# Moving a node tile's products, its norm and the spilled gate units ahead of the last groups of a period

## The chip, the cores and the metric

The kernel runs on one core of one Trainium2 chip. The metric is the device time of one execution in microseconds (us), taken as the median of several runs. A profile comes from one further execution. TensorE is called PE in the rows (PEld is its weight load), VectorE DVE, ScalarE ACT, GpSimd POOL and SyncE SP.

## The reference

A graph network of two layers on 2500 nodes of width 256 and 80,000 edges that are sorted by their target node. `_layernorm` has no gain and no bias.

```
# layer 0: relational graph convolution with 4 bases, 8 relations
W   = einsum('rb,bio->rio', comp, basis)
out = segment_sum((x @ W[r])[src, etype], dst) + x @ loop_weight + bias
x   = layernorm(x + out)
# layer 1: gated message passing
ei   = concat([x[src], edge_attr])                 # 256 + 64 wide
core = relu(ei @ W1 + b1) @ W2 + b2
gate = sigmoid(ei @ Wg + bg)
out  = layernorm(segment_sum(gate * core, dst) + x) * gamma + beta
x    = layernorm(x + out)
```

## The kernel before, in words

**Edges.** The 80,000 edges are 625 tiles of 128. Five tiles are a group, so there are 125 groups. Layer 0 works by groups. Layer 1 works by chunks of two tiles (313) and by bodies of 20 tiles ("quads").

**Layer 0.** For each group, POOL gathers five tiles of rows of `x` by `src` (`gather_x`, L504) into one of `RING0 = 5` places of `x_rows`. DVE makes the weighted one-hot matrix `whot` (L1124 to L1157). PE multiplies rows and `whot` into a bank (L832, 10 products, each recorded as two), and DVE adds the bank to the running sums `sumT0` at the group's window of nodes (`add`, L1168). PE may start a group when four of its tiles are there, and waits once more for the fifth.

**Node tiles.** The 20 tiles of 125 nodes are finished while groups go on. For node tile n: ACT copies its sums to `stage` (`begin`, L567). PE multiplies bias, `x` and the loop weight into bank 0 (`mix_x`, L767 to L772), then adds eight basis products (`mix_sums`, L783, in two halves of four). DVE takes mean and variance (`variance0`, L1255, L1258), ACT the root (L577), DVE the norm (`norm0`, L1262, L1266). PE turns the result (`turn_x1`, L799), ACT copies it (`x1T`, L581), PE multiplies it by the first-layer weights of layer 1 (`table`, L808), DVE adds the bias (`table_s`, L1280), and ACT's queue stores it as rows of `node_table` (L588, L589). That table is what layer 1 gathers. The last node tile, 19, needs the sum of the last group; it reads `sumT0` in place. While DVE takes its norm, PE runs eight filler products (`keep_warm`, L792).

**Order.** Everything is written out by hand. A period is 25 groups (`PERIOD`), and in one period four node tiles are finished. `periods` calls `time(u, i)` for place u of period i. `node0_at(u, i, lag)` gives the node tile that is due `lag` groups after its sums are complete. Before the change PE does `mix_sums` half 0 at lag 1, half 1 at lag 2, and turn, table and the next tile's `mix_x` at lag 4. DVE does the variance at lag 3, norm and beta at lag 4, `table_s` at lag 5. Behind the last period `DRAIN0 = 12` more places finish node tile 19. POOL and SP run by rounds of five groups.

**Spilled units.** A part of the gates' edge products (edge attributes by Wg) doesn't fit in the banks during layer 1, so it is computed during layer 0: 150 units of two tiles. SP loads a unit's edge attributes (`load_spilled`, L417) five places after its due place, PE multiplies two places after it (`spilled_gates`, L819, 2 products of each tile, four records for a unit), DVE copies (`spill`, L1238), and SP stores to `edge_gates` seven places after it (L422). SP's counts run ahead of PE's, because a `src_slot` load for a group is issued when the group five earlier has been gathered. Before, `SPILL_UNITS` gives two units to each of the first three places of every five.

**Between the layers.** SP waits for the last mix, loads the first edges (`edge_f`, L448), a group's `src` (L452) and five blocks of the stored gates (`z_s`, L458, 256 KB each). POOL waits until the whole `node_table` is stored, and then gathers its rows of 2 KB (L520). A chunk of layer 1 needs two gathered tiles.

**Layer 1.** For each chunk PE turns gathered rows (L982), multiplies the edges (L964 to L971), and does the second product in three parts (L996 to L998). A spilled chunk (places 1, 3, 5, 7, 9 of ten) takes its gate products from `z_s`.

Of the kernel before, what the change touches and what calls it, by code (L numbers as in the profile page):

```python
# [15 lines left out]
QUAD = 4  # L16
RING0 = 5
PERIOD = 25
# [7 lines left out]
SPILLED = (1, 3, 5, 7, 9)  # L26
SPILL_UNITS = ((0, 1), (2, 3), (4, 5), (), ())
PRE_BANKS = (0, 1, 2, 0, 1, 2, 0, 1, 2, 1)


def build(nc, x, xT, src, dst, etype, edge_T, edge_spilled_T, basis, comp, loop_w, bias0,
          W1, b1, W2, b2, Wg, bg, gamma, beta, out):
    N, D = x.shape
    G = src.shape[0]
# [4 lines left out]
    NT = N // NODE_TILE  # L39
    PAIRS = G // 2  # L40
    QUADS = G // QUAD
# [5 lines left out]
    KB = C * NB  # L47
    PER_ROUND = sum(len(unit) for unit in SPILL_UNITS)
    SPILLS = PER_ROUND * (G // RING0)
    SPILLED_QUADS = SPILLS // len(SPILLED)  # L50
    assert SPILLED_QUADS * len(SPILLED) == SPILLS and SPILLED_QUADS == QUADS - 1 and PER_ROUND % 2 == 0
    assert G % QUAD == 1 and NT * NODE_TILE == N and 2 * DE == P and KB == 8
# [9 lines left out]
    with ctx:  # L62
# [124 lines left out]
        sum1_begun, table_out, xb_ready, xb_out = sem("sum1_begun"), sem("table_out"), sem("xb_ready"), sem("xb_out")  # L187
# [24 lines left out]
        def static(v):  # L212
            return isinstance(v, int)
# [12 lines left out]
        def slot0(q):  # L226

            return (0, 1, 0, 1, 2)[q % RING0]

        def periods(eng, step):  # L230


            for u in range(PERIOD):
                step(u, 0)
            with eng.Fori(1, G // PERIOD) as i:
                for u in range(PERIOD):
                    step(u, i)
            for u in range(DRAIN0):
                step(u, G // PERIOD)
# [91 lines left out]

        def spills_at(q, i, lag):


            i, q = i + (q - lag) // RING0, (q - lag) % RING0
            if static(i) and not 0 <= i < G // RING0:
                return []
            return [(PER_ROUND * i + r, r % 2, PER_ROUND // 2 * i + r // 2) for r in SPILL_UNITS[q]]

# [58 lines left out]
        def _(sp):  # L398
# [25 lines left out]

            def load0(q, g, i):
                if not (static(g) and g >= G):
                    load_src0(q, g, i)
                for s, half, _ in spills_at(q, i, RING0 + 2):
                    store_gates(s, half)
                for s, half, _ in spills_at(q, i, RING0):  # L430
                    load_spilled(s, half)

            for g in range(2 * RING0):
                load0(g % RING0, g, g // RING0)
            with sp.Fori(2, G // RING0) as i:
                for q in range(RING0):
                    load0(q, RING0 * i + q, i)
            for g in range(G, G + RING0 + 2):
                load0(g % RING0, g, g // RING0)

# [23 lines left out]

            for four in range(QUAD):
                load_edges(four, 0)
                if four == 0:
                    for half in range(2):
                        sp.wait_ge(z0_out[half], 16 * (SPILLS // 2))
                    sp.wait_ge(xb_out, 16 * NT)  # L470
                load_gates(four, 0)
            load_gates(QUAD, 0)
            with sp.Fori(1, NT + 1) as it:
                for four in range(QUAD):
                    load_edges(four, it)
                    load_gates(four, it)
                load_gates(QUAD, it)
                load_nodes(it - 1)
            with sp.Fori(NT + 1, QUADS - 1) as it:
                for four in range(QUAD):  # L480
                    load_edges(four, it)
                    load_gates(four, it)
                load_gates(QUAD, it)
            for four in range(QUAD):
# [260 lines left out]
        def _(pe):  # L745
# [77 lines left out]
            def layer0(windows):  # L823
# [31 lines left out]
                def time(u, i):  # L855
                    for s, half, turn in spills_at(u % RING0, PERIOD // RING0 * i + u // RING0, 2):
# [23 lines left out]

                def alone(q, g, i):
                    for s, half, turn in spills_at(q, i, 2):
                        spilled_gates(s, half, turn)
                    group(q, g, i)

                if windows == 1:
                    periods(pe, time)
                else:
                    rounds(pe, RING0, alone)
                    whole(0)  # L890
                    with pe.Fori(1, NT) as n:
                        whole(n)
# [165 lines left out]
        def _(dve):  # L1058
# [71 lines left out]
            def layer0(windows):  # L1130
# [44 lines left out]
                if windows == 1:  # L1175
                    def time(u, i):
                        if (n := node0_at(u, i, 4)) is not None:
                            norm0(n)
                        if (n := node0_at(u, i, 5)) is not None:
                            table(n)  # L1180
# [10 lines left out]
                        spill(u % RING0, PERIOD // RING0 * i + u // RING0)  # L1191
# [8 lines left out]
                else:  # L1200
                    def group(q, g, i):
                        comp_of_edges(g)
# [12 lines left out]
                        settle(dve)  # L1215
                        spill(q, i)

# [6 lines left out]
                    split_weights()  # L1224
                    rounds(dve, RING0, group)
                    dve.wait_ge(sum0_added, G * windows)
# [4 lines left out]

            def spill(q, i):

                for s, half, turn in spills_at(q, i, 2):
# [294 lines left out]
```

## Time and profile before

| what | value |
|---|---|
| median of 3 runs | 1744.71 us (1743.94 to 1745.7) |
| the profiled execution | 1743.72 us, of which the span is 1741.5 us |
| PE busy | 1566.8 us (90%) |
| DVE, ACT, POOL busy | 1241.8, 749.0, 1212.9 us |
| DMA | 375.43 MB, mean 216 GB/s |

The span is cut by its stages: layer 0 is the part in which POOL issues `x_rows` gathers, until about 791 us; the passage to layer 1 runs until the first chunks are in work, about 825 us; layer 1 is the rest. Busy shares over the whole span mix the three and say little about any of them.

### The profile page before, as it was taken

Reading aid. Unit: us, or ns where it says so; the run is one execution under the profiler, and the core shown is the slowest. Engines: PE = TensorE matmul, PEld = TensorE weight load, DVE = VectorE, ACT = ScalarE, POOL = GpSimd, SP = SyncE. Lnnn points to the kernel's source line nnn. Section 1 sums busy time; section 2 is a strip of 40 time slices with the busy share of each in tenths; the row PEclk is TensorE's granted clock in tenths of the full one; section 3 lists DMA queues with packets and bytes.
Section 4 is the critical chain, followed back from the end, with each engine's and each line's share of the span. In section 5 each row is a group of like instructions: output and inputs, shape, how many; then the busy total and the mean of one; then the engine's idle time right before and its main releaser. Section 6 shows DMA issues by size and latency. Waiting matters only on the chain.

```text
span 1741.5 us, 39693 instructions
## 1 busy us (share of the span) xinstructions
PE 1566.8 (90%) x12020; PEld 1401.7 (80%) x12020; DVE 1241.8 (71%) x2528; ACT 749.0 (43%) x1283; POOL 1212.9 (70%) x1257
## 2 busy tenths in 40 slices
PE   5798788888979888887999999999999999999996
PEld 4676666676767677775999999999999999999996
DVE  6455555555655555653888888888888888888886
ACT  3000000000000000002777777777878787878784
POOL 7777777777777777773777677667666666666661
PEclk9899899988988988998999999999999999999998
DMA  6566566565655656655888888888888888888871
GB/s 206 164 182 188 166 194 187 172 186 175 196 175 170 194 170 179 189 175 178 273 277 255 260 257 267 257 266 252 259 254 260 254 258 250 253 248 255 247 228 48
DMA packets 201217, 375.43 MB, mean 216 GB/s; under 512 B 71937, under 2 KB 91982, under 8 KB 201138
## 3 DMA queue, kind: packets, MB, share of 16 engines
q0 software_dynamic: 80000, 245.84, 47.2%
q1 hardware_dynamic: 104232, 112.86, 20.6%
q10 hardware_dynamic: 16906, 15.82, 3.1%
q8 instruction: 32, 0.52, 0.1%
q14 instruction: 47, 0.39, 0.1%
HBM read 324.82 MB, written 49.56 MB: 215 GB/s over the span
## 4 chain that ended last, share of the span: by engine, by line
PE 41%; POOL 24%; issue 16%; DVE 11%; ACT 3%; DMA 3%; DVEq 2%; POOLq 0%; SPq 0%; ACTq 0%
POOL x_rows L504 24%; PE bank L996 6%; PE bank L964 6%; PE bank L998 6%; PE bank L997 6%; PE bank L982 5%; PE bank L832 4%; DVE msg L1380 2%; PE bank L924 2%; DMA x_rows<-in_x,src_slot 2%; PE bank L819 2%; DVE h_lo L1402 1%; PE bank L783 1%; DVE edge_r L1292 1%; PE bank L971 1%
## 5 line engine op out<-in xcount | busy, mean ns | idle before, releaser
L520 POOL DMA_INDIRECT rows<-node_table,src_slot x625 | 616.0, 986 | 298.8 <-issue 166.4
L504 POOL DMA_INDIRECT x_rows<-in_x,src_slot x625 | 594.0, 950 | 193.4 <-issue 188.3
L832 PE MATMUL bank<-whot,x_rows 128*128 128x128 f32 x2500 | 356.8, 307 | 118.0 <-DMA x_rows<-in_x,src_slot 98.7
L832 PEld LDWEIGHTS bank<-whot,x_rows 128*128 128x128 f32 x2500 | 339.0, 219 | 145.0 <-issue 96.1
L996 PE MATMUL bank<-w_hi,h_hi 128*128 128x256 f32 x1250 | 348.7, 279 | 6.5 <-ACT bank L697 6.5
L998 PE MATMUL bank<-w_hi,h_lo 128*128 128x256 f32 x1250 | 347.6, 278 | 0.0
L997 PE MATMUL bank<-w_lo,h_hi 128*128 128x256 f32 x1250 | 346.8, 277 | 0.0
L996 PEld LDWEIGHTS bank<-w_hi,h_hi 128*128 128x128 f32 x1250 | 234.6, 188 | 9.5 <-issue 8.9
L1402 DVE SCALAR_TENSOR_TENSOR h_lo<-bank,h_hi 128x512 fp32r<-128x512 f32 x313 | 214.7, 686 | 32.2 <-ACT h_hi L684 30.6
L684 ACT ACTIVATE h_hi<-bank 128x512 fp32r<-128x512 f32 x313 | 185.4, 592 | 120.5 <-PE bank L982 117.4
L692 ACT ACTIVATE rows<-rows 128x512 f32<-128x512 f32 x313 | 196.9, 629 | 89.2 <-DVE rows L1395 87.8
L997 PEld LDWEIGHTS bank<-w_lo,h_hi 128*128 128x128 f32 x1250 | 234.8, 188 | 0.0
L998 PEld LDWEIGHTS bank<-w_hi,h_lo 128*128 128x128 f32 x1250 | 234.6, 188 | 0.0
L1380 DVE TENSOR_TENSOR msg<-rows,bank 128x512 f32<-128x512 f32 x313 | 212.6, 679 | 30.2 <-PE bank L924 29.0
L982 PE MATMUL bank<-ident,rows 128*128 128x128 f32 x1250 | 190.7, 275 | 4.8 <-DMA rows<-node_table,src_slot 4.8
L964 PE MATMUL bank<-edge_r,we_hi 128*128 128x256 f32 x626 | 190.2, 326 | 3.8 <-DVE edge_r L1292 2.4
L697 ACT ACTIVATE bank<-b_bc 128x512 f32<-128x512 f32 x313 | 187.0, 598 | 0.2 <-DVE msg L1380 0.2
L1238 DVE COPY z_s<-bank 128x512 f32<-128x512 f32 x150 | 101.9, 690 | 110.7 <-PE bank L819 93.4
L1168 DVE TENSOR_TENSOR sumT<-sumT,bank 128x256 f32 x125 | 52.8, 422 | 170.4 <-PE bank L832 147.6
L964 PE MATMUL bank<-edge_r,we_lo 128*128 128x256 f32 x626 | 161.5, 281 | 0.0
L982 PEld LDWEIGHTS bank<-ident,rows 128*128 128x128 f32 x1250 | 142.3, 141 | 18.7 <-issue 12.4
L819 PE MATMUL bank<-we,e_f 64*128 64x256 f32 x600 | 150.3, 390 | 5.8 <-DMA e_f<-in_edge_spilled_T 5.6
(115 smaller groups left out, 2064.4 us busy)
## 6 DMA issues: line engine op xcount, KB each, us to landing
edge_gates<-z_s SPq DMA_DIRECT2D x150, 256.0 KB, 2.7
z_s<-edge_gates SPq DMA_DIRECT2D x150, 256.0 KB
edge_f<-in_edge_T SPq DMA_DIRECT2D x125, 160.0 KB
x_rows<-in_x,src_slot POOLq DMA_INDIRECT x625, 3.4
rows<-node_table,src_slot POOLq DMA_INDIRECT x625, 4.2
e_f<-in_edge_spilled_T SPq DMA_DIRECT2D x150, 64.0 KB
node_table<-table_s ACTq DMA_DIRECT2D x20, 224.0 KB
src_slot<-in_src SPq DMA_DIRECT2D x250, 2.5 KB, 1.8
```

Of the source, the lines that this page charges most:

```text
L504: pool.indirect_dma_start(out=x_rows[:, q * GROUP + j, :], out_offset=None, in_=x, in_offset=bass.IndirectOffsetOnAxis(ap=src_slot[:, q, j ...
L520: pool.indirect_dma_start(out=rows[:, at, :], out_offset=None, in_=h_table, in_offset=bass.IndirectOffsetOnAxis(ap=src_slot[:, four, j:j + ...
L692: act.activation(gates, gates, ACT.Sigmoid).then_inc(gate_ready, 1)
L697: act.activation(by_edge(4 + ten % 2, u, ten), b2_bc[:, :].rearrange("p (o d) -> p o d", o=1).to_broadcast([P, width_of(u), D]), ACT.Copy) ...
L832: last = pe.matmul(bank[5 + slot][:, c * NB * WIN:(c + 1) * NB * WIN], x_rows[:, q * GROUP + j, c * P:(c + 1) * P], whot[:, slot, j, :, :] ...
L964: last = pe.matmul(bank[mine[0]][:, c * 2 * P:(c * 2 + width) * P], part[:, c * P:(c + 1) * P], edges, start=(c == 0 and part is we_hi), s ...
L982: last = pe.matmul(bank[banks_of(u, ten)[0]][:, to:to + P], rows[:, at + j, c * P:(c + 1) * P], ident[:, :], is_transpose=True, start=Fals ...
L996: pe.matmul(to, hi, w2_hi[:, c, :], start=False, stop=False, skip_group_check=True)
L997: pe.matmul(to, hi, w2_lo[:, c, :], start=False, stop=False, skip_group_check=True)
L998: last = pe.matmul(to, lo, w2_hi[:, c, :], start=False, stop=(c == C - 1), skip_group_check=True)
L1380: dve.tensor_tensor(msg[:, msg_slots(u, ten), :], rows[:, row_slots(u, ten)[1], D:2 * D], by_edge(4 + ten % 2, u, ten), ALU.mult).then_inc ...
L1402: dve.scalar_tensor_tensor(out=h_lo[:, half, :, 0:wide], in0=pre_turned(u, ten), scalar=0.0, in1=h_hi[:, half, :, 0:wide].bitcast(F32), op ...
```

## The change

Three things are changed, all in the order in which instructions are written; nothing is computed in another way.

1. `SPILL_UNITS` becomes a table over the 25 places of a period: 30 units over the first 21 places, one or two each, none in the last four. Seen from PE, which is two places later, no unit stands in places 23 and 24 of a period, one in place 22. SP's load and store loops and the unused branch for wide groups are written by periods (`groups`) for it.
2. `mix_sums` does both halves at lag 1. The variance goes from lag 3 to 2, norm and beta from 4 to 3, PE's turn, table and next `mix_x` from 4 to 3, and `table_s` from 5 to 4.
3. Between the layers SP issues the loads of edge groups 0 and 1 first, waits for the stores of gates and beta rows as before and now also for the whole `node_table`, and only then loads the gates.

```diff
-SPILL_UNITS = ((0, 1), (2, 3), (4, 5), (), ())
+SPILL_UNITS = (2, 1, 2, 1, 2, 1, 1, 2, 1, 2, 1, 1, 2, 1, 2, 1, 2, 1, 1, 2, 1) + (0,) * 4
...
+        def groups(eng, step, behind=0):
+            for u in range(PERIOD):
+                step(u, u, 0)
+            with eng.Fori(1, G // PERIOD) as i:
+                for u in range(PERIOD):
+                    step(u, PERIOD * i + u, i)
+            for u in range(behind):
+                step(u, G + u, G // PERIOD)
...
+        def spills_at(u, i, lag):
+            i, u = i + (u - lag) // PERIOD, (u - lag) % PERIOD
...
+            first = sum(SPILL_UNITS[:u])
+            return [(PER_PERIOD * i + r, r % 2, PER_PERIOD // 2 * i + r // 2)
+                    for r in range(first, first + SPILL_UNITS[u])]
...
+            groups(sp, load0, RING0 + 2)
...
-            for four in range(QUAD):
-                load_edges(four, 0)
-                if four == 0:
-                    for half in range(2):
-                        sp.wait_ge(z0_out[half], 16 * (SPILLS // 2))
-                    sp.wait_ge(xb_out, 16 * NT)
-                load_gates(four, 0)
-            load_gates(QUAD, 0)
+            load_edges(0, 0)
+            load_edges(1, 0)
+            for half in range(2):
+                sp.wait_ge(z0_out[half], 16 * (SPILLS // 2))
+            sp.wait_ge(xb_out, 16 * NT)
+            sp.wait_ge(table_out, 32 * NT)
+            load_gates(0, 0)
+            load_gates(1, 0)
+            load_edges(2, 0)
+            load_gates(2, 0)
+            load_edges(3, 0)
+            load_gates(3, 0)
+            load_gates(4, 0)
...
# PE, time(u, i)
-                    if (n := node0_at(u, i, 4)) is not None:
+                    if (n := node0_at(u, i, 3)) is not None:
                         turn_x1(n)
...
                     if (n := node0_at(u, i, 1)) is not None:
                         mix_sums(n, 0, static(n) and n == NT - 1)
-                    if (n := node0_at(u, i, 2)) is not None:
                         mix_sums(n, 1, static(n) and n == NT - 1)
...
# DVE, time(u, i)
+                        if (n := node0_at(u, i, 3)) is not None:
+                            norm0(n)
                         if (n := node0_at(u, i, 4)) is not None:
-                            norm0(n)
-                        if (n := node0_at(u, i, 5)) is not None:
                             table(n)
...
-                        for lag, work in ((3, variance0), (4, add_beta)):
+                        for lag, work in ((2, variance0), (3, add_beta)):
```

PE at the end of the last period, before, from the products of group 121 on. `whot,x_rows` is a group, `basis_sb` a half of a node tile's mix, `we,e_f` spilled units, `x_s` the turn, `wx,x1T` the table, `ones_f` to `loop_sb` the next tile's `mix_x`.

```order
L832 MATMUL bank<-whot,x_rows 128x128 x10
L783 MATMUL bank<-basis_sb,stage 125x256 x4
L819 MATMUL bank<-we,e_f 128x256 x4
L832 MATMUL bank<-whot,x_rows 128x128 x10
L783 MATMUL bank<-basis_sb,stage 125x256 x4
L819 MATMUL bank<-we,e_f 128x256 x2
L819 MATMUL bank<-we,e_f 128x256 x2
L832 MATMUL bank<-whot,x_rows 128x128 x10
L819 MATMUL bank<-we,e_f 128x256 x2
L819 MATMUL bank<-we,e_f 128x256 x2
L799 MATMUL bank<-ident,x_s 128x125 x2
L808 MATMUL bank<-wx,x1T 125x512 x2
```

The next tile's `mix_x`, group 124, and then node tile 19 follow. The same place with the change, again from group 121 on, up to node tile 19's mix:

```order
L850 MATMUL bank<-whot,x_rows 128x128 x10
L801 MATMUL bank<-basis_sb,stage 125x256 x8
L837 MATMUL bank<-we,e_f 128x256 x2
L850 MATMUL bank<-whot,x_rows 128x128 x10
L817 MATMUL bank<-ident,x_s 128x125 x2
L826 MATMUL bank<-wx,x1T 125x512 x2
L785 MATMUL bank<-bias_row,ones_f 125x256
L787 MATMUL bank<-ident,xT_s 125x128 x2
L790 MATMUL bank<-loop_sb,xT_s 125x256 x2
L850 MATMUL bank<-whot,x_rows 128x128 x10
L850 MATMUL bank<-whot,x_rows 128x128 x10
L801 MATMUL bank<-basis_sb,sumT 125x256 x8
```

Behind group 121 there stand one unit instead of six, and turn, table and `mix_x` have moved from between groups 123 and 124 to between 122 and 123. Nothing stands between the last two groups.

SP between the layers, before (`edge_f` the edges, `src_slot` a group's indices, `z_s` the gates):

```order
L448 DMA edge_f<-in_edge_T 64x640
L452 DMA src_slot<-in_src 128x5
L458 DMA z_s<-edge_gates 128x512
L448 DMA edge_f<-in_edge_T 64x640
L452 DMA src_slot<-in_src 128x5
L458 DMA z_s<-edge_gates 128x512
```

And with the change:

```order
L455 DMA edge_f<-in_edge_T 64x640
L459 DMA src_slot<-in_src 128x5
L455 DMA edge_f<-in_edge_T 64x640
L459 DMA src_slot<-in_src 128x5
L465 DMA z_s<-edge_gates 128x512 x2
```

Both pairs of edges stand ahead of the first two gate loads, and all five gate loads stand behind the wait for the table.

## Rows read from the trace of the kernel before

**Rows 1.** Windows of four stages; busy us (instructions), granted clock, DMA share, GB/s.

```profile
core 0: us, PE busy (x) PEld busy (x) DVE busy (x) ACT busy (x) POOL busy (x), PEclk, DMA share, GB/s
60.00:790.00 730.00, 614.93 (x3494) 511.95 (x3492) 403.57 (x943) 40.90 (x75) 552.35 (x584) 0.91 0.61 181
840.00:1700.00 860.00, 852.58 (x7864) 803.93 (x7863) 749.03 (x1389) 656.47 (x1132) 592.14 (x602) 1.00 0.83 256
```

**Rows 2.** Waits of POOL, 60 to 800 us: total us, times, longest.

```profile
POOL x_rows L504 <- issue: 176.4, 579, 0.3
POOL x_rows L504 <- DVEq L1173: 1.5, 5, 0.3
```

**Rows 3.** The chain that ended last, 769.93 to 799.68 us: start, length, what.

```profile
769.93 4.01 DMA x_rows<-in_x,src_slot
...
774.18 3.86 PE bank L832 x20
778.04 1.73 PE bank L783 x8
779.76 1.92 PE bank L819 x8
781.68 2.43 PE bank L832 x20
...
790.19 1.06 PE bank L819 x4
...
797.32 2.25 PE bank L832 x20
799.68 0.43 DVE sumT L1168
```

**Rows 4.** Timeline, 772 to 800 us: start, length, engine, work, [idle before].

```profile
772.35 0.42 DVE L1168 TENSOR_TENSOR sumT<-sumT,bank 128x256 f32 x1 [1.08 <-issue]
...
788.40 0.42 DVE L1255 BATCH_NORM_STATS2 stats<-bank 125x6 f32<-125x256 f32 x1
...
789.80 0.55 DVE L1266 TENSOR_SCALAR x_s<-bank,mv,rstd 125x256 f32<-125x256 f32 x1
789.94 0.94 POOL L504 DMA_INDIRECT x_rows<-in_x,src_slot  x1 [0.30 <-issue]
```

**Rows 5.** `x_rows` gathers from 700 to 800 us.

```profile
DMA to landing us min/median/max: 2.9/3.5/3.9
```

**Rows 6.** The chain that ended last, 809.62 to 821.58 us.

```profile
809.62 0.33 ACTq L588
809.97 4.00 DMA node_table<-table_s
814.03 0.76 issue
814.79 1.17 POOL rows L520
815.96 0.30 issue
816.27 5.27 DMA rows<-node_table,src_slot
```

**Rows 7.** Timeline, 800 to 817 us: beta-row store, then gate loads.

```profile
806.48 0.27 ACTq L586 DMA_DIRECT2D x_beta_rows<-xb_s  x1
...
809.22 0.34 SPq L458 DMA_DIRECT2D z_s<-edge_gates  x1
```

**Rows 8.** Windows of 1 us; the last two columns are DMA share and GB/s.

```profile
811.00:812.00 1.00, 0.59 (x2) 0.05 (x1) 0.00 (x0) 1.00 (x1) 0.00 (x0) 0.61 1.01 386
812.00:813.00 1.00, 0.00 (x0) 0.00 (x0) 0.00 (x0) 0.99 (x3) 0.00 (x0) 0.50 1.08 311
817.00:818.00 1.00, 0.00 (x0) 0.00 (x0) 0.00 (x0) 0.00 (x0) 0.69 (x2) 0.50 1.04 404
824.00:825.00 1.00, 1.00 (x7) 1.00 (x7) 0.49 (x1) 0.54 (x2) 0.71 (x1) 0.56 0.79 205
```

**Rows 9.** Waits of SP's queue, 60 to 795 us.

```profile
SPq L417 <- PE bank L819: 202.5, 93, 15.5
```

More of the change, by code:

```diff
@@ L47, in build @@
     KB = C * NB
-    PER_ROUND = sum(len(unit) for unit in SPILL_UNITS)
-    SPILLS = PER_ROUND * (G // RING0)
+    PER_PERIOD = sum(SPILL_UNITS)
+    SPILLS = PER_PERIOD * (G // PERIOD)
     SPILLED_QUADS = SPILLS // len(SPILLED)
-    assert SPILLED_QUADS * len(SPILLED) == SPILLS and SPILLED_QUADS == QUADS - 1 and PER_ROUND % 2 == 0
+    assert SPILLED_QUADS * len(SPILLED) == SPILLS and SPILLED_QUADS == QUADS - 1 and PER_PERIOD % 2 == 0 and len(SPILL_UNITS) == PERIOD
     assert G % QUAD == 1 and NT * NODE_TILE == N and 2 * DE == P and KB == 8
@@ L330, in spilled @@
             return ten in SPILLED and not (static(u) and u >= PER * SPILLED_QUADS)
-        def spills_at(q, i, lag):
-            i, q = i + (q - lag) // RING0, (q - lag) % RING0
-            if static(i) and not 0 <= i < G // RING0:
+        def spills_at(u, i, lag):
+            i, u = i + (u - lag) // PERIOD, (u - lag) % PERIOD
+            if static(i) and not 0 <= i < G // PERIOD:
                 return []
-            return [(PER_ROUND * i + r, r % 2, PER_ROUND // 2 * i + r // 2) for r in SPILL_UNITS[q]]
+            first = sum(SPILL_UNITS[:u])
+            return [(PER_PERIOD * i + r, r % 2, PER_PERIOD // 2 * i + r // 2)
+                    for r in range(first, first + SPILL_UNITS[u])]
         def banks_of(u, ten):
@@ L423, in store_gates, with load0 @@
                              z0_s[:, half, :]).then_inc(z0_out[half], 16)
-            def load0(q, g, i):
+            def load0(u, g, i):
                 if not (static(g) and g >= G):
-                    load_src0(q, g, i)
-                for s, half, _ in spills_at(q, i, RING0 + 2):
+                    load_src0(u % RING0, g, PERIOD // RING0 * i + u // RING0)
+                for s, half, _ in spills_at(u, i, RING0 + 2):
                     store_gates(s, half)
-                for s, half, _ in spills_at(q, i, RING0):
+                for s, half, _ in spills_at(u, i, RING0):
                     load_spilled(s, half)
[L433 to L439, printed above, removed]
+            groups(sp, load0, RING0 + 2)
             sp.wait_ge(layer0_summed, 1)
@@ L463, in load_nodes, with load_body @@
                              xb_dram[nodes(n), :]).then_inc(xb_in, 16)
-            for four in range(QUAD):
-                load_edges(four, 0)
-                if four == 0:
-                    for half in range(2):
-                        sp.wait_ge(z0_out[half], 16 * (SPILLS // 2))
-                    sp.wait_ge(xb_out, 16 * NT)
-                load_gates(four, 0)
-            load_gates(QUAD, 0)
+            load_edges(0, 0)
[11 more added lines that the diff above has]
+            load_gates(4, 0)
+            def load_body(it):
+                load_edges(0, it)
+                load_gates(0, it)
+                load_edges(1, it)
+                load_gates(1, it)
+                load_edges(2, it)
+                load_gates(2, it)
+                load_edges(3, it)
+                load_gates(3, it)
+                load_gates(4, it)
             with sp.Fori(1, NT + 1) as it:
[L474 to L477, printed above, removed]
+                load_body(it)
                 load_nodes(it - 1)
             with sp.Fori(NT + 1, QUADS - 1) as it:
[L480 to L483, printed above, removed]
+                load_body(it)
             for four in range(QUAD):
@@ L855, in time @@
                 def time(u, i):
-                    for s, half, turn in spills_at(u % RING0, PERIOD // RING0 * i + u // RING0, 2):
+                    for s, half, turn in spills_at(u, i, 2):
                         spilled_gates(s, half, turn)
-                    if (n := node0_at(u, i, 4)) is not None:
+                    if (n := node0_at(u, i, 3)) is not None:
                         turn_x1(n)
@@ L879, in whole, with alone @@
                     table(n)
-                def alone(q, g, i):
-                    for s, half, turn in spills_at(q, i, 2):
+                def alone(u, g, i):
+                    for s, half, turn in spills_at(u, i, 2):
                         spilled_gates(s, half, turn)
-                    group(q, g, i)
+                    group(u % RING0, g, PERIOD // RING0 * i + u // RING0)
                 if windows == 1:
@@ L888, in layer0 @@
                 else:
-                    rounds(pe, RING0, alone)
+                    groups(pe, alone)
                     whole(0)
@@ L1190, in time @@
                             release_rows()
[L1191 to L1192 removed]
+                        spill(u, i)
+                        for lag, work in ((2, variance0), (3, add_beta)):
                             if (n := node0_at(u, i, lag)) is not None:
@@ L1200, in layer0, with group @@
                 else:
-                    def group(q, g, i):
+                    def group(u, g, i):
                         comp_of_edges(g)
@@ L1215, in group @@
                         settle(dve)
-                        spill(q, i)
+                        spill(u, i)
                     def whole(n):
@@ L1224, in layer0 @@
                     split_weights()
-                    rounds(dve, RING0, group)
+                    groups(dve, group)
                     dve.wait_ge(sum0_added, G * windows)
@@ L1230, in layer0, with spill @@
                         whole(n)
-            def spill(q, i):
-                for s, half, turn in spills_at(q, i, 2):
+            def spill(u, i):
+                for s, half, turn in spills_at(u, i, 2):
                     dve.wait_ge(z0_ready, s + 1)
```

## The prediction, made before the result was known

> **What bounds the kernel now.** I cut the span into stages first. In layer 0 PE is busy 614.93 us of 730 at a mean clock of 0.91, in layer 1 it is busy 852.58 us of 860 at 1.00 [rows 1]. So layer 1 is bound by PE, and whatever makes it start earlier makes it end earlier by as much. Layer 0 is not bound by PE. POOL's waits there show 176.4 us in 579 pieces of 0.3 us, which is the pause between two of its gathers, and 1.5 us for anything else [rows 2]. A gather with its pause takes 0.95 + 0.30 = 1.25 us, a group 6.25 us, and the last gather starts at 789.94 us [rows 4] whatever PE does, unless PE or DVE falls so far behind that POOL must wait. The change can therefore win only between 790 and some 825 us, where nothing else is running. The chain of waits says who sets this passage. It leaves the gathers at the data of group 121 (769.93 + 4.01) and stays on PE from 774.18 until DVE adds the last group at 799.68 [rows 3]. Data of the last gather lands 3.5 us after its start, at most 3.9 [rows 5], so by 793.4 to 793.8; PE starts the last group at about 797.2 and ends it near 799.6. PE is late because of what stands ahead of that group. Behind it comes node tile 19's chain, the table's store, and the first gathers of layer 1 [rows 6].
>
> **The change part by part.**
>
> *Spilled units, and the node tile a group sooner.* The order on PE is certain from the listing. Prices are steps of the chain [rows 3]: half a mix 1.73 us, two units 1.92 us (0.96 each), a group 2.43 us behind other work. Before, from 778.04: two rounds of half mix, two units and a group, 2 x (1.73 + 1.92 + 2.43) = 12.16, to 790.2; two units 2.18 (1.06 of it in the row); then turn, table and mix_x until 797.32, which is 4.95; group 124 in 2.25. After, from the same 778.04: both halves of mix 3.46, one unit 0.96, group 122 in 2.43, to 784.9. Turn needs the norm of node tile 18. Its mix ends at 781.5; DVE is then at the copy of the one unit, which PE ends at 782.5, so the copy is done near 783.3; statistics to norm take 790.35 - 788.40 = 1.95 us [rows 4], to 785.3. PE turns at about 785.4, half a us late. Turn, table and mix_x take 4.95, to 790.4; group 123 2.43, to 792.8; group 124 2.25, to 795.1. The fifth tile of group 124 is there by 793.8, when PE is still in the first four. Against 799.6 that is **4.5 us sooner**. The bounds: were only the data late, group 124 could end at 793.4 + 0.5 = 793.9, or 5.7 us sooner. If DVE's order costs (the norm, then the hot matrices of group 123, then table_s ahead of those of 124) another 1.5 us, it is 3.0.
>
> What of it is moved elsewhere: the same 30 units a period now lie in the first 21 places. The heaviest place on PE becomes one with two units, turn, table, mix_x and a group, 1.92 + 4.95 + 2.43 = 9.3 us against the 6.25 of a group; the places behind it have one unit, 3.4 us, and make it good within two. That combination stands in the program before as well. The block of eight products holds up a group for 1.73 us more than before. The cover is POOL's lead: when POOL begins group 122 at 772.4, DVE has just added group 120 (772.35 [rows 4]), while POOL needs only group 117 released. That is three groups, 18.7 us. I cost it at nothing. On DVE the waits keep their relation to PE: mix, variance, norm and table_s all move by one place.
>
> *The tail of node tile 19.* From the add at 799.68 to table_s and its store at 809.62 the same instructions run in the same order; they move by 4.5 and cost nothing.
>
> *Gates behind the table.* Before, a gate load leaves at 809.22, and a second and more edges soon after; the table is stored at 809.62 and 809.97 and has landed only at 813.97 [rows 6, 7]. DMA is full in that time, 1.01 and 1.08 of its share at 386 and 311 GB/s [rows 8]. With the change the edges are loaded earlier and nothing else is in flight. The nearest row for an undisturbed store is the beta rows': issued 806.48, and SP, which waits for it, goes on at 809.22, 2.74 us [rows 7]. It has half the bytes. From 809.97 I take 2.7 instead of 4.0: **1.3 us sooner**. Bounds: 0 (a store of this size takes 4.0 anyway) and 1.6.
>
> The new wait stands on SP ahead of the gate loads. Queued behind it are five gate loads, edges 2 and 3 and their indices. Edges 2 and 3 aren't needed for five chunks; gates 0 are needed by the second chunk. But all of it, 5 x 256 + 2 x 160 = 1600 KB, now leaves in one burst together with POOL's first gathers. Before, gates 0 and 1 and edges 2 were ahead, and 3 x 256 + 160 = 928 KB went beside them. The second gather took 5.27 us to land [rows 6], 1.8 more than the 3.5 of rows 5, with DMA at 404 GB/s and full [rows 8]. By bytes, before: 928 KB and four gathers of 256 KB, 1952 KB, until the second chunk's rows are there; after: 2624 KB. At 0.36 MB a us, the mean of the saturated rows, the difference of 672 KB is 1.9 us, but the burst starts about 0.9 us earlier relative to the landing of the table than the first gather's data does, so about 1 us is left for the second chunk and nearly nothing for the first. I take **0.7 us later**. Bounds: 0.4 sooner (for gates 3 and 4 are now issued nearer to the first two gathers' end) and 1.9 later.
>
> The Trainium skill, "DMA: Bandwidth & Descriptors", section "Queues, rings and completion order", has each DMA engine take turns between its queues a packet at a time. By that rule a gather gets about half the rate while gates are queued, whatever was asked first, and the first two gathers would be held by as many bytes of gates as they have themselves, before and after alike; the term would then be near 0 and the sum 0.7 us lower.
>
> *Sum.* -4.5 - 1.3 + 0.7 = -5.1 us. The profiled execution took 1743.72, so 1738.6 on its footing. It lies 1.0 us below the median of the runs and just below the lowest of them; on the median's footing the result is 1739.6. I write **1739.2**.
>
> **The rivals.**
>
> *The last group doesn't come forward as far.* PE might wait for node tile 18's norm: turn moves one place up, behind only one group, and DVE has its unit copy, the norm, a group's hot matrices and table_s in one row. For it: the turn already waits by my own sum. Against it: DVE is busy 403.57 us of 730 in layer 0 [rows 1]. If each link is late by a us or so, the 4.5 becomes 2.0, and the sum -2.6: 1742.0, within what counts as the same.
>
> *The burst eats the gain.* If gates are served ahead of gathers, all 1.31 MB stand before the first chunk: 3.6 us instead of 0.7, and the total is -5.8 + 3.6 = -2.2: 1742.3. PE's clock is at 0.50 until 824 us, 0.56 in that us [rows 8], that is at 1.2 GHz; a hole between the first chunks could keep it there longer, with every us costing half.
>
> *POOL is stopped in layer 0 (slower).* SP's loop grows from about 40 to about 185 rows of the listing, a period instead of a round. If SP comes late with `src_slot`, POOL stops and all ends later. SP is blocked at times up to 15.5 us behind PE's units [rows 9]. It loads the slots when a group's data is there, 4 x 6.25 - 3.5 = 21.5 us before POOL needs them; less 15.5 and about 2 us for the load, 4 us are left. From there it decides: a stop of 2 us in each of the 5 periods gives 10 us, less the 5.1: 1749. Against it: POOL never waited for SP in rows 2, and the units are spread more evenly now, which shortens SP's longest block.
>
> The Trainium skill, "Runtime: NRT & Kernel Launch", section "Instruction fetch mechanics", says that a taken branch to a target outside the sequencer's two-page window forces a fetch before execution goes on; the longer SP loop could fall under it. No row here has its price.
>
> *The change does nothing at the tail* because the spread units leave PE behind at place 21: only the table's 1.3 less 0.7 is left, 1744.1. Against it: PE waits for data right before group 121 [rows 3], with two light places ahead of it in the new order too.
>
> **How the numbers follow.** Chance of the forecast 0.74, of the late last group 0.11, of the burst 0.08, of no change at the tail 0.03, of a stopped POOL 0.04. The bounds of the three terms added give -7.7 to -1.1 us; ends together are unlikely. The range is 1736.5 to 1743, which takes in both middle rivals. A measurement here can't tell less than 0.2%, 3.5 us, from no change, so faster means under 1741.2. A part of the forecast's own spread lies above this, and a part of the two rivals below it: faster 0.78, same 0.18, slower 0.04.
>
> **What would show it.** The add of the last group at about 795.2 instead of 799.7, with PE going from group 123 to 124 without a pause. The table's DMA in the chain near 2.7 us instead of 4.0, and layer 1's first gather at about 809 instead of 814.8. The second gather's landing in 5 to 6.5 us. The last x_rows gather still at 790 us; if it is later, the third rival holds. Layer 1 from there on of the same length. Wrong would be a last add later than 798, a table store of 4 us with an idle DMA, or first rows that land over 7 us after issue.

## The result and the profile after

| | before | changed |
|---|---|---|
| median of 12 runs | 1744.85 us (1742.74 to 1746.48) | 1738.80 us (1734.69 to 1743.01) |
| ratio | | 0.9968 (95%: 0.9960 to 0.9975) |
| profiled execution | 1743.72 us, span 1741.5 | 1734.69 us, span 1732.9 |

The change takes 5.6 us off, by the ratio, between 4.4 and 7.0. The profiled execution of the changed kernel is the fastest of its twelve, so its 9.0 us under the profile of before overstates the change by about 3 us. Each term read from it is therefore checked below on the profiles of other kernels that share the term.

POOL's waits in layer 0, 60 to 800 us, of the changed kernel (total us, times, longest); [rows 2] answer to them.

```profile
POOL x_rows L522 <- issue: 175.5, 576, 0.3
POOL x_rows L522 <- DVEq L1190: 2.1, 7, 0.3
POOL x_rows L522 <- DMA src_slot<-in_src: 0.3, 1, 0.3
```

POOL paces layer 0 as before. It waited once for SP's indices, for 0.3 us. The last `x_rows` gather starts at 788.99 us here and at 789.94 before. That is scatter and no gain: over the profiles of all kernels below it starts at 789.5 us on average with the old units and at 789.6 with the spread ones (788.70 to 791.56). Layer 1, 840 to 1700 us, in the same view as [rows 1] (DMA share and GB/s last):

```profile
840.00:1700.00 860.00, 853.91 (x7889) 806.44 (x7889) 749.01 (x1392) 657.66 (x1136) 592.27 (x600) 1.00 0.82 256
```

PE is busy 1.33 us longer of the 860 than before. Nobody would stop at such a difference, and the trace also holds 25 more records of PE than the other. But layer 1 did get a little faster, as is shown below.

The chain that ended last, from the data of group 124 to the second chunk of layer 1 (start, length, what); [rows 3, 6] answer to it:

```profile
787.74 2.79 DMA x_rows<-in_x,src_slot
790.53 0.23 issue
790.76 2.48 PE bank L850 x20
...
793.36 0.43 DVE sumT L1185
793.84 3.73 PE bank L801 x16
...
803.31 0.33 ACTq L606
803.67 2.11 DMA node_table<-table_s
805.84 0.76 issue
...
810.74 6.27 DMA rows<-node_table,src_slot
...
817.05 0.69 PE bank L999 x2
```

Before, the chain stayed on PE from group 121 to the last add. Now it goes back to POOL at the last group. The timeline of the changed kernel around it:

```profile
787.28 2.39 PE L850 MATMUL bank<-whot,x_rows 128*128 128x128 f32 x20
...
788.99 0.95 POOL L522 DMA_INDIRECT x_rows<-in_x,src_slot  x1 [0.30 <-issue]
...
790.76 2.47 PE L850 MATMUL bank<-whot,x_rows 128*128 128x128 f32 x20 [1.09 <-DMA x_rows<-in_x,src_slot]
```

PE ends group 123 at 789.67 and then waits 1.09 us for data, where the prediction had it go on without a pause. The last add comes 4.37 us after the last gather's start, where it was 9.74 (799.68 - 789.94 in [rows 3, 4]). The table's DMA takes 2.11 us in the chain instead of 4.00 [rows 6]. Against that the fourth gather, which completes the second chunk's rows, lands 6.27 us after its start. Between them, DMA is full with the gates' burst (windows of 1 us, in the columns of [rows 8]):

```profile
815.00:816.00 1.00, 0.69 (x2) 0.29 (x2) 0.15 (x1) 0.43 (x1) 0.69 (x2) 0.50 1.07 412
816.00:817.00 1.00, 0.00 (x0) 0.00 (x0) 0.00 (x0) 0.00 (x0) 0.70 (x2) 0.50 1.04 406
820.00:821.00 1.00, 1.00 (x8) 1.00 (x8) 0.27 (x1) 0.28 (x1) 0.70 (x2) 0.61 0.67 188
```

PE does nothing from 816 to 817 at a granted clock of 0.50, the lower of its two levels, and isn't back at the upper one for good before the window that starts at 821.

### The profile page after: what moved, and what is told of

It is laid out like the page before. It is cut to its first block, busy times and chain, and to the rows that moved or that the text cites. A ratio compares the mean times of both kernels' runs of the same rounds, so it can differ in the third digit from the quotient of the medians.

```text
span 1732.9 us, 39514 instructions
## 1 busy us (share of the span) xinstructions
PE 1582.1 (91%) x12020; PEld 1408.8 (81%) x12020; DVE 1240.7 (72%) x2528; ACT 748.8 (43%) x1283; POOL 1213.7 (70%) x1257
## 4 chain that ended last, share of the span: by engine, by line
PE 37%; POOL 28%; issue 16%; DVE 11%; ACT 3%; DMA 3%; DVEq 2%; POOLq 0%; SPq 0%; ACTq 0%
POOL x_rows L522 27%; PE bank L1013 6%; PE bank L1015 5%; PE bank L1014 5%; PE bank L981 5%; PE bank L999 5%; PE bank L850 3%; DVE msg L1397 3%; DMA x_rows<-in_x,src_slot 2%; PE bank L941 2%; DVE rows L1412 2%; DVE h_lo L1419 2%; DVE edge_r L1309 2%; PE bank L988 1%; PE bank L987 1%
## 5 line engine op out<-in xcount | busy, mean ns | idle before, releaser
L850 PE MATMUL bank<-whot,x_rows 128*128 128x128 f32 x2500 | 362.8, 309 | 97.2 <-DMA x_rows<-in_x,src_slot 74.8
L850 PEld LDWEIGHTS bank<-whot,x_rows 128*128 128x128 f32 x2500 | 342.6, 221 | 133.2 <-issue 102.4
L585 ACT ACTIVATE stage<-sumT 128x1000 f32 (+1 forms) x19 | 19.7, 1038 | 393.5 <-DVE sumT L1185 393.5
L837 PE MATMUL bank<-we,e_f 64*128 64x256 f32 x600 | 165.2, 408 | 3.1 <-DMA e_f<-in_edge_spilled_T 3.0
```

The costliest lines, as they stand in the source:

```text
L850: last = pe.matmul(bank[5 + slot][:, c * NB * WIN:(c + 1) * NB * WIN], x_rows[:, q * GROUP + j, c * P:(c + 1) * P], whot[:, slot, j, :, :] ...
```

## The experiments

Three distances are read from each profile. D is from the start of the last `x_rows` gather to the last add. T is the table's DMA in the chain. F is from the first gather of layer 1 to the first group of sums of layer 1 that stands whole in the chain (PE's 40 records of the sums, at 852.39 us in the profile of before): how well layer 1 starts. M is from a later such mark (1191.53 before) to one near the end (1688.97 before), 497.4 us: how fast it runs. Ratios are to the kernel before, measured in turn with it on one chip. In the tables the medians of kernels from different sessions aren't compared, since before itself was at 1744.85, 1744.3, 1743.1 and 1742.97 in the four sessions; ratios are.

### The parts one by one

The first kernel is the changed one with the node lags and the gate loads of before; the second is the kernel before with only these lags; the third is before with only the gate loads of the change; the fourth is the changed kernel without them.

```diff
# a_spill_only, from the changed kernel; b_lags_only makes the opposite edit to the kernel before
-                    if (n := node0_at(u, i, 3)) is not None:
+                    if (n := node0_at(u, i, 4)) is not None:
                         turn_x1(n)
...
                         mix_sums(n, 0, static(n) and n == NT - 1)
+                    if (n := node0_at(u, i, 2)) is not None:
                         mix_sums(n, 1, static(n) and n == NT - 1)
...
-                        for lag, work in ((2, variance0), (3, add_beta)):
+                        for lag, work in ((3, variance0), (4, add_beta)):
# a_spill_only and d_no_gates; c_gates_only makes the opposite edit to the kernel before
-            load_edges(1, 0)
...
-            sp.wait_ge(table_out, 32 * NT)
...
+            for four in range(QUAD):
+                load_edges(four, 0)
...
+                load_gates(four, 0)
+            load_gates(QUAD, 0)
```

> The kernel before with the spread spilled units alone (old lags, old gate loads). Theory: the whole gain of the tail is that PE has five units less behind group 121, and that two units now stand just ahead of group 121, so that PE has no long pause there and multiplies it at the full clock. Then group 124 is bound by its data, the last add comes 4.3 to 4.8 us after the start of the last x_rows gather (9.7 before, 4.4 with the whole change), and the time is 5 to 6 us under before. Rival (the node tile's earlier norm is needed as well): PE waits for the norm between groups 123 and 124, the last add comes 7 to 8 us after the last gather, and the gain is 2 to 3 us.

> The kernel before with the node tile's lags alone (both halves of the mix at lag 1, norm and table a group sooner). Theory: PE has the same work behind group 121 as before, only in another order, so group 124 ends as late as before: last add 9 to 10 us after the last gather's start, time within 1 us of before. Rival (the lags carry the gain): add 2 us or more sooner, time 2 to 4 us under before.

> The kernel before with the gate loads behind the table's store alone. Theory: the table's store lands 1.9 us sooner (2.1 us in the chain instead of 4.0), but the five gate loads then run beside the first gathers and the second chunk's rows come 1.8 us later relative to the table; the two cancel and the time is within 1 us of before. Rival as forecast (-1.3 and +0.7): 0.6 us under before, which 5 rounds hardly tell from the first. Rival that the burst costs more than it gives: slower by 1 us or more.

> The changed kernel with the old gate loads. Theory as for the gates alone: the table's store takes 4.0 us in the chain again, the first chunks' rows come closer together, and the time is that of the changed kernel within 1 us, 5 to 6 us under before. If the gates' place is worth what the profile's 1.9 us says, it is 1.5 to 2 us slower than the changed kernel.

| kernel | ratio (95%) | D | T | F |
|---|---|---|---|---|
| before | 1 | 9.74 | 4.00 | 37.60 |
| changed | 0.9968 (0.9960 to 0.9975) | 4.37 | 2.11 | 40.15 |
| spread units alone | 0.9969 (0.9958 to 0.9980) | 5.45 | 5.02 | 38.75 |
| lags alone | 1.0002 (0.9993 to 1.0011) | 11.53 | 5.05 | 37.58 |
| gates alone | 1.0004 (0.9995 to 1.0013) | 7.73 | 3.59 | 40.28 |
| changed without gates | 0.9970 (0.9958 to 0.9982) | 6.01 | 3.98 | 38.76 |

The edit with the spread units alone has the whole gain. (It also holds the longer unused branches, which will matter below.) The chain of that kernel:

```profile
775.56 4.61 PE bank L844 x20
780.17 2.14 PE bank L795 x8
782.31 1.06 PE bank L831 x4
783.37 2.43 PE bank L844 x20
785.80 1.73 PE bank L795 x8
787.53 2.34 PE bank L844 x20
...
794.65 2.25 PE bank L844 x20
```

There is one unit (L831, 1.06 us) where [rows 3] have six, and the two half mixes (L795) still stand apart, with no loss. The rival falls, as PE didn't wait for the norm. Of the theory two points fall: group 121 did not run at the full clock (4.61 us), and D is 5.45, not 4.3 to 4.8. The lags alone leave time as it was, as PE has the same work behind group 121 in any order. But their D of 11.53 is above the 9 to 10 that were expected: in this profile group 121 takes 4.61 us and the eight mix products behind it 4.22, where [rows 3] have 3.86 and twice 1.73.

The gates alone change nothing, and taking them from the changed kernel changes nothing. What they save in T they lose in F, though T alone was expected at 2.1 for them: T 3.59 and 2.11 with them against 3.98 to 5.05 without, F 40.2 with them against 37.6 to 38.8 without. The chain of the kernel with the gates alone:

```profile
816.41 6.70 DMA rows<-node_table,src_slot
...
823.15 0.69 PE bank L988 x2
```

### Does the burst delay the first rows, and the clock the first chunks?

```diff
# g_spaced
             load_gates(0, 0)
+            load_edges(2, 0)
+            sp.wait_ge(row_in[1], 16)
             load_gates(1, 0)
-            load_edges(2, 0)
+            load_edges(3, 0)
+            sp.wait_ge(row_in[3], 16)
             load_gates(2, 0)
-            load_edges(3, 0)
+            sp.wait_ge(row_in[5], 16)
             load_gates(3, 0)
# h_warm
+                def warm(n):
+                    for _ in range(n):
+                        pe.matmul(bank[6][:, :], we_hi[:, 0:P], we_hi[:, :])
...
+                        if j == 1 and static(u) and u < 2:
+                            warm(3)
                         pe.wait_ge(row_in[at + j], row_count(ten, it))
...
+                if windows == 1:
+                    warm(9)
                 edge_products(0, 0, 0)
+                if windows == 1:
+                    warm(9)
                 ticks(pe, tick)
```

> The changed kernel with the gate loads spaced: the first gates and edges 2 right behind the table, gates 1 when the second gathered tile has landed, gates 2 after the fourth, gates 3 and 4 after the sixth. Theory: the burst of gate loads is what delays the first rows; then the second chunk's fourth tile, which PE turned 10.4 us after the first gather's start, comes at 8.5 to 9, and the time is 1 to 1.5 us under the changed kernel (ratio to before about 0.996). Rival: the rows' landing is bound by the gathers themselves; then 10 us and no change.

> The changed kernel with filler products on PE in its pauses between the layers (9 before the first edge products, 9 behind them, 3 in each of the first two chunks' wait for rows). They write a bank that is overwritten later. Theory: PE's clock fell to 0.50 in the pause at 806 us and came back only at 820.7; with fillers it stays at 1.00, the first edge products take 1.2 us instead of 2.1, and chunks 1 and 2 go at full speed, which gives 1.5 to 2 us. Rival: the first chunks are bound by their rows, and only the 4 us of half clock behind the last wait count, or the fillers themselves stand in the way: 0 to 1 us, or slower.

> Spaced gates and fillers together. Theory: with rows sooner and the clock full, both add: 2.5 to 3.5 us under the changed kernel, 8.5 us under before (ratio 0.995). Rival: each covers the other, so that it is as the better of the two.

| kernel | ratio (95%) | median | D | T | F |
|---|---|---|---|---|---|
| spaced gates | 0.9948 (0.9935 to 0.9962) | 1734.80 | 4.75 | 3.68 | 38.92 |
| fillers | 0.9957 (0.9943 to 0.9971) | 1735.27 | 4.34 | 3.52 | 39.47 |
| both | 0.9944 (0.9930 to 0.9958) | 1734.11 | 7.63 | 3.47 | 38.45 |

With spaced gates the second chunk's last gather lands in 4.43 us instead of 6.27. PE turns its rows 8.3 us after the start of the first gather instead of 10.4, and F falls by 1.2:

```profile
812.41 4.43 DMA rows<-node_table,src_slot
...
816.88 0.69 PE bank L1002 x2
```

The time is about 9 us under before, that is 3.5 us below the changed kernel by the two ratios. Their intervals overlap (0.9962 and 0.9960), and the two kernels were measured on different chips, so it is likely better and by how much isn't settled. It was expected to be 1 to 1.5 us. The fillers give 1.9 us by the ratios, as expected, but with intervals that overlap more. They keep the clock up in the first pause but not through the next (windows of 2 us; the clock is third from the end):

```profile
806.00:808.00 2.00, 1.42 (x8) 0.92 (x7) 1.29 (x2) 1.30 (x3) 0.09 (x1) 1.00 0.00 0
808.00:810.00 2.00, 2.00 (x14) 1.74 (x12) 0.26 (x1) 0.00 (x0) 1.70 (x2) 1.00 0.77 266
...
812.00:814.00 2.00, 0.68 (x3) 0.69 (x4) 0.00 (x0) 0.00 (x0) 1.70 (x2) 0.75 1.09 282
814.00:816.00 2.00, 1.70 (x7) 0.88 (x5) 0.27 (x1) 0.00 (x0) 1.39 (x3) 0.50 1.02 332
```

With both edits the clock is 1.00 throughout, because the rows come before PE has paused long:

```profile
814.00:816.00 2.00, 0.97 (x6) 0.66 (x5) 0.00 (x0) 0.00 (x0) 1.68 (x2) 1.00 0.73 209
816.00:818.00 2.00, 1.54 (x11) 0.96 (x9) 1.03 (x2) 0.97 (x2) 1.39 (x3) 1.00 0.80 217
```

Yet the time is no better than with the spaced gates, within the intervals. The two cover each other, as the rival said. This kernel has the lowest median of all that ran, 9.8 us under before by the ratio.

### Why is layer 1 shorter?

Lining up the marks of the first profiles gave a surprise: M was 497.4, 496.2 and 496.7 us in the three kernels with the old units (before, lags, gates) and 494.6, 494.4 and 494.7 in the three with spread ones, though the units are long done in layer 1. What the spread units also change is the length of the program: the branch for wide groups, which these inputs never enter, is written out by 25 groups instead of five. So that was tested alone, then by engine, then the other way round.

```diff
# e_long_else: both edits; i_dve_else: DVE's alone; j_pe_else: PE's alone (in the kernel before)
-                    rounds(pe, RING0, alone)
+                    groups(pe, lambda u, g, i: alone(u % RING0, g, PERIOD // RING0 * i + u // RING0))
...
-                    rounds(dve, RING0, group)
+                    groups(dve, lambda u, g, i: group(u % RING0, g, PERIOD // RING0 * i + u // RING0))
# k_short_else, from the changed kernel
-                    groups(pe, alone)
+                    rounds(pe, RING0, group)
...
-                        spill(u, i)
...
-                    groups(dve, group)
+                    rounds(dve, RING0, group)
```

> The kernel before, with only the branches for wide groups (which this data never takes) of PE and DVE written out by periods of 25 groups instead of rounds of five, so that layer 1's code lies further on in the program. Question: the profiles of the three kernels with spread units run 494.4 to 494.7 us between two marks of layer 1 (sums of body 12 and of body 30), the three without 496.2 to 497.4, though no instruction of layer 1 differs. Theory: the place of the code does it; then this kernel shows 494.5 us between the marks and is 2 us faster than before. Rival: it comes with the units' order or from chance; then 496 to 497.5 between the marks and the time of before within 1 us.

> The kernel before with only DVE's branch for wide groups written out by periods. Theory: DVE's loop of layer 1 is the one whose place in the program counts; then 494.5 to 495 us between the marks (sums of bodies 12 and 30) and 2 us faster than before. Rival: PE's place counts; then 496 to 497.5 and the time of before.

> The kernel before with only PE's branch for wide groups written out by periods. Theory (DVE's place counts): 496 to 497.5 us between the marks, time of before within 1 us. Rival (PE's place counts): 494.5 to 495 us, 2 us faster.

> The changed kernel with the branches for wide groups of PE and DVE by rounds of five groups again; these branches, which this data never takes, leave the spilled units out. Theory: layer 1's code lies where it lay before, so 496 to 497.5 us between the marks, and 2 us slower than the changed kernel, that is only 3.5 to 4 us under before (ratio 0.998). Rival: the 2 us belong to the order of the units; then 494.5 us and 5.6 us under before.

| kernel | ratio (95%) | M |
|---|---|---|
| before, both branches long | 0.9986 (0.9977 to 0.9995) | 495.0 |
| before, DVE's branch long | 0.9986 (0.9977 to 0.9995) | 494.6 |
| before, PE's branch long | 1.0000 (0.9991 to 1.0009) | 496.6 |
| changed, both branches short | 0.9962 (0.9948 to 0.9976) | 494.3 |

The marks stand in the chain; DVE's branch long:

```profile
1189.78 2.29 PE bank L935 x40
...
1684.33 2.29 PE bank L935 x40
```

and PE's branch long:

```profile
1191.75 2.29 PE bank L935 x40
...
1688.37 2.30 PE bank L935 x40
```

Code that never runs makes the kernel 2.4 us faster if it is DVE's, and does nothing if it is PE's. That is shown, and with it that a part of the change's gain can't be put down to the order of the work.

Where the time goes can be read from the traces. Twice in each body of layer 1 DVE adds two sums (`sumT`) and goes on with the rows of a spilled chunk (`rows<-z_s`). The second of these places, before:

```profile
1271.94 0.57 DVE L1371 TENSOR_TENSOR sumT<-sumT,bank 128x64 f32 x2
1272.54 0.69 DVE L1395 TENSOR_TENSOR rows<-z_s,rows 128x512 f32<-128x512 f32 x1
```

With DVE's branch long, at the same place of the same body:

```profile
1269.63 0.57 DVE L1382 TENSOR_TENSOR sumT<-sumT,bank 128x64 f32 x2
1270.11 0.69 DVE L1406 TENSOR_TENSOR rows<-z_s,rows 128x512 f32<-128x512 f32 x1
```

From the start of the adds to the start of the rows it is 0.60 us before and 0.48 with the long branch. Each of the 17 bodies between the marks has such a step in the kernel before: 15 of 0.59 to 0.60 us at this place and, in the first two bodies, one of 0.85 each. All others there, and all of the kernel with DVE's long branch, take 0.48 to 0.50. Against that the 17 steps make 2.2 us. It sorts all fourteen profiles without an exception: the five in which M is 496.2 or more have 1.8 to 2.2 us of it, the nine in which M is 495.0 or less have none. The two longest steps also show among DVE's waits from 1192 to 1683 us, as a line that the kernel before and the one with PE's branch long have, and the kernels with DVE's branch long and the changed one have not (here: PE's branch long):

```profile
DVE rows L1406 <- issue: 0.6, 2, 0.3
```

It is DVE waiting for nothing that the profile shows. Ahead of the first mark every such step takes 0.48 to 0.50 us in either kernel, and the stretch from the first whole sums to this mark is the same (339.1 us before, 339.2 with DVE's branch long). So the loss begins at a certain body and sits at one place in it. What DVE does in the 0.1 us, no trace shows.

The last kernel goes against the simple form of the theory: with the branches short again the changed kernel should have gone back to 496 to 497.5, and stays at 494.3, which is the number of the rival (the order of the units does it). Its steps at the adds are 0.48 us too. But the order of the units can't be the whole of it, since the long branch gives the same with the old order. And its DVE code ahead of layer 1 isn't that of before either, as its unused branch leaves out the copies of the units. That it is the exact place of DVE's loop and not the branch's length fits all the kernels that ran, but is argued and not shown.

### Was it the clock that kept PE behind?

Before, PE pauses 3.4 us ahead of group 121 and the clock falls: 0.50 in the windows 774 to 776 us. Group 121 takes 3.86 us [rows 3]. In the changed kernel two units stand in that pause, and the group took 2.47.

```diff
# m_warm121, in the kernel before
+                    if u == 21 and not static(i):
+                        pe.wait_ge(split_w, 4)
+                        pe.wait_ge(table_ready, node0_at(u, i, 1))
+                        for _ in range(12):
+                            pe.matmul(bank[2][:, :], we_hi[:, 0:P], we_hi[:, :])
```

> The kernel before with 12 filler products on PE ahead of group 21 of each period but the first, in the pause in which PE waits for the rows of group 121 at the end. Theory: that pause lets PE's clock fall to 0.50, so that group 121 takes 3.9 to 4.6 us instead of 2.5; without it the last add comes 7.5 to 8 us after the start of the last gather in place of 9.6, and the time is 1.5 to 2 us under before. Rival: the clock plays no part and PE is simply behind: 9.5 us and the time of before.

The ratio is 1.0003 (0.9994 to 1.0012). The fillers did their work, the clock is 1.00 in 774 to 776:

```profile
774.00:776.00 2.00, 2.00 (x17) 1.91 (x16) 0.55 (x2) 0.00 (x0) 1.59 (x2) 1.00 0.45 131
```

but D is 8.78, between the 7.5 to 8 of the theory and the 9.5 of the rival and inside the span of kernels without fillers (7.73 to 11.53), and the time doesn't move. The chain says why:

```profile
781.20 4.36 DMA x_rows<-in_x,src_slot
785.56 0.23 issue
785.79 2.47 PE bank L832 x20
788.26 1.92 PE bank L819 x8
```

A faster group 121 only makes PE wait for the data of group 123, and from there two units, turn, table, mix_x and group 124 stand in the way as ever. The clock at group 121 is not what the time hangs on; the units and the tile's work behind group 123 are.

## Why the prediction was right, and where not

The forecast was 1739.2 us with a range of 1736.5 to 1743.0; it came to 1738.8. The sum was -5.1, the ratio says -5.6. But two terms were put too favourably and one was missed, and these errors nearly cancel; that the sum came out so close is luck.

**The last group.** Forecast -4.5, between -5.7 and -3.0. In the two profiles it is -5.4 (9.74 to 4.37), but one pair is too little. Averaged over profiles, D is 9.4 us for the six kernels that keep the old units and have no fillers (7.73 to 11.53) and 5.7 us for the seven with spread ones (4.34 to 7.63): -3.7 us. The mechanism is shown by the spread units alone: their gain of 5.4 us is more than the 2.4 us that the unused branch gives by itself, and the chain has the missing units. What was put too high is the state of PE at group 121: a sum taken from one profile holds one state of clock and data, and the kernels with one and the same order scatter by 3 to 4 us. One wait was overlooked. SP loads a unit's edges behind stores and units, and two units ahead of group 121 can come too late. In the last kernel of the branches (D 7.14) PE waits for them:

```profile
PE bank L837 <- DMA e_f<-in_edge_spilled_T: 1.6, 1, 1.6
```

The node tile's earlier norm, which stood in the same term, carries nothing (1.0002). The prediction never priced it apart from the units, though the same sum would have shown that the lags don't change what stands behind group 121.

**The tail of node tile 19.** Forecast unchanged. From the last add to the store of the table it is 9.95 us after (793.36 to 803.31) and 9.94 before [rows 3, 6]. Right.

**The table's store.** Forecast -1.3. T averages 3.1 us over the six kernels with the loads behind the table (2.1 to 3.7) and 4.5 over the eight others (3.8 to 5.1): -1.4. Right.

**The gates' burst.** Forecast +0.7, bounds -0.4 to +1.9. F is 40.2, 40.3 and 42.6 us in the three kernels with the burst and no fillers (changed, gates alone, changed with short branches) and 38.2 on average in the eight that load the old way: +2.0 in the first two, +2.9 over all three, above the bound either way. This is the term of the sum that was mis-sized. The difference of 672 KB, 1.9 us by itself, was partly written off against an earlier start of the burst. While DMA is full (1.04 to 1.07 of its share) the gathers land late, PE pauses (1.20 us ahead of the second chunk's last rows), and its clock stays at 0.50 for the work that follows, until after 820 us. The Trainium skill, "DMA: Bandwidth & Descriptors", section "Queues, rings and completion order", has each DMA engine take turns between its queues a packet at a time. The term near 0 that the prediction worked out from it doesn't fit these rows: with the five loads in one burst the gather takes 6.27 and 6.70 us, with them spaced 4.43. The rival "the burst eats the gain" was right in that the burst costs more than it was put at, and too dear with 3.6 us.

**Layer 1 of the same length.** The prediction took this as given, and it is the step that failed. M fell by 2.8 us in the two profiles, and lengthening DVE's unused branch alone gives 2.4 us, of which the steps at DVE's adds are 2.2. The prediction had looked at this growth only on SP, where it expected harm if any.

**The rivals.** POOL wasn't stopped; its one new wait is 0.3 us. PE waited 0.2 to 0.3 us for the norm of node tile 18 and not the 2.5 us of the first rival.

The terms as measured, -3.7 - 1.4 + 2.0 - 2.4, give -5.5 us, and -4.6 with the burst at +2.9, beside the -5.6 of the ratio. The profiles can't place them better than to a us, and the paired runs say of the two terms of the gates only that together they lie between 0.9 us saved and 2.3 us lost (1.0004, 0.9995 to 1.0013).

## What to carry to other kernels

Take work that nobody waits for out of the places ahead of the last group of a stage, when the engine has idle room earlier; in this kernel that brought the last add about 3.7 us forward. When a load is moved behind a transfer to free the bandwidth, look at what it meets instead, and space it by what has landed. And before an edit of the order is praised for a gain of a few tenths of a per cent, compare a stretch that it doesn't touch: here 2.4 us came from code that never runs. Lining up the same instructions of one body in a fast and a slow profile, start by start, finds the place.

## What the runs showed of the hardware

- The length of a branch on DVE that is never taken changes the speed of a later loop: 497.4 us between two marks before, 494.6 and 495.0 in two kernels with the longer branch, and 0.14% of the whole time in both. The same on PE gives nothing. The loss lies at one step of each body, in most of them 0.60 us instead of 0.48.
- TensorE's granted clock went from 1.00 to 0.50 (2.4 to 1.2 GHz) after PE had been idle from 770.8 to 774.2 us in the profile of before; with fillers in that pause it stayed. It doesn't fall there in every profile: the kernel with the gates alone, whose order on PE is the same, paused 2.25 us at this place instead of 3.37 and kept 1.00.
- A gather of 256 KB that lands in 4.4 us beside spaced loads takes 6.3 to 7.3 us beside five loads of 256 KB in one burst (four kernels).
